# Twelve of sixteen attention batches in a run-time loop of two batches each, instead of written out

### What does this kernel compute?

```python
def _L0_cond_ref(x, mask, Wq, Wo):          # x (16, 512, 1024), mask (16, 1024) of 0/1
    NH = 8
    NEG = -1e+30
    B, D, T = x.shape
    dk = D // NH
    scale = 1.0 / jnp.sqrt(jnp.asarray(dk, x.dtype))
    xt = jnp.transpose(x, (0, 2, 1))
    q = xt @ Wq.T
    qh = q.reshape(B, T, NH, dk).transpose(0, 2, 1, 3)
    scores = scale * jnp.einsum('bhqd,bhkd->bhqk', qh, qh)
    cmask = mask[:, None, None, :]
    rmask = mask[:, None, :, None]
    logits = (scores * cmask + (1.0 - cmask) * NEG) * rmask
    attn = jax.nn.softmax(logits, axis=-1)
    ctx = jnp.einsum('bhqk,bhkd->bhqd', attn, qh)
    ctx = ctx.transpose(0, 2, 1, 3).reshape(B, T, D)
    out = ctx @ Wo.T
    return jnp.transpose(out, (0, 2, 1))
x = x + _L0_cond_ref(x, cond_2048, L0_cond_Wq, L0_cond_Wo)
```

### What does the change do?

The 14 middle batches were a Python loop, written out 14 times on each engine. After the change, batches 1 and 14 are written out, and batches 2 to 13 are six passes of a run-time loop, whose body holds two batches. Inside the body `b` is a register, so every wait value that grows with the batch number is worked out from it while the kernel runs; the buffer parity (0, 1) stays a constant. This holds for each of the five engines, which all call this function. `at_least`, which leaves out a wait on zero or less, always waits where the value is not a constant. The order of the work on each engine is the same.

```diff
--- before.py
+++ after.py
@@ -382,8 +382,11 @@
 
             front, first, mid, last, tail_plan = plan
             batch(0, 0, first, False, True)
-            for b in range(1, B - 1):
-                batch(b, b % 2, mid, True, True)
+            batch(1, 1, mid, True, True)
+            with eng.Fori(2, B - 2, 2) as b:
+                batch(b, 0, mid, True, True)
+                batch(b + 1, 1, mid, True, True)
+            batch(B - 2, 0, mid, True, True)
             batch(B - 1, 1, last, True, False)
             tail(tail_plan)
```

### What did one profiled run look like?

How to read it: one execution, slowest core, us unless ns; L and a number is a source line. 1 busy time by engine, 2 the same in 40 slices (tenths; PEclk the granted TensorE clock), 3 DMA queues, 4 the chain that set the end, 5 groups by cost and what they waited for, 6 DMA issues and landing times.

```text
span 1781.6 us, 33056 instructions
## 1 busy us (share of the span) xinstructions
PE 1638.1 (92%) x10956; PEld 1252.5 (70%) x10956; DVE 1184.3 (66%) x2704; ACT 856.5 (48%) x2055; POOL 1358.8 (76%) x1165
## 2 busy tenths in 40 slices
PE   6688999999999999989999998999999899999995
PEld 4556777777777777767777777767777677777763
DVE  5347666676767667676676767666676766667673
ACT  1135545463554546455454645545464554546351
POOL 5358787887878788787778878787787877788752
PEclk9679999999999999999999999999999999999997
DMA  3334353443435344353534434353443435344310
GB/s 102 74 81 107 83 138 79 124 103 99 113 86 135 78 125 103 99 119 82 137 76 124 104 99 115 86 136 77 124 104 100 117 83 135 78 120 106 95 49 27
DMA packets 93808, 179.07 MB, mean 101 GB/s; under 512 B 24704, under 2 KB 24832, under 8 KB 93632
## 3 DMA queue, kind: packets, MB, share of 16 engines
q1 hardware_dynamic: 64448, 109.71, 27.1%
q0 software_dynamic: 29184, 67.17, 13.2%
HBM read 36.77 MB, written 33.55 MB: 39 GB/s over the span
## 4 chain that ended last, share of the span: by engine, by line
PE 67%; POOL 12%; issue 9%; DVE 7%; ACT 3%; SPq 0%; DMA 0%; POOLq 0%; ACTq 0%; DVEq 0%
PE misc L1099 20%; PE ctx_psum L1066 15%; PE max_scores L1038 8%; PE scores L1053 8%; PE scores L1056 6%; POOL small_Pacc L554 5%; PE misc L1157 4%; POOL small_xg L488 3%; PE misc L1125 3%; DVE small_mxp L842 3%; ACT small_Pt L712 3%; POOL small_xsum L542 2%; POOL small_idx_cur L481 1%; PE misc L1111 1%; PE misc L1147 1%
## 5 line engine op out<-in xcount | busy, mean ns | idle before, releaser
L842 DVE TENSOR_REDUCE small_mxp<-max_scores 108x1 f32<-108x270 f32 x1280 | 538.8, 435 | 389.2 <-PE max_scores L1038 344.3
L712 ACT ACTIVATE small_Pt<-scores,small_kbias 108x270 f32<-108x270 f32 x1280 | 553.0, 485 | 451.0 <-PE scores L1056 368.8
L554 POOL TENSOR_TENSOR small_Pacc<-small_Pacc,small_Pt 108x540 f32<-108x540 f32 x384 | 534.4, 1392 | 149.6 <-ACT small_Pt L712 141.9
L1038 PE MATMUL max_scores<-small_ops 128*108 128x270 f32 x1280 | 401.4, 332 | 41.1 <-DVE small_mxp L842 36.1
L1066 PE MATMUL ctx_psum<-small_Pt,small_V 108*64 108x270 f32 x2560 | 318.5, 396 | 0.0
L872 DVE RECIPROCAL small_rsum<-small_rsum 128x67 f32<-128x67 f32 (+1 forms) x512 | 241.2, 534 | 115.3 <-ACT small_rsum L658 96.0
L1053 PE MATMUL scores<-small_ops 128*108 128x270 f32 x1280 | 307.0, 306 | 10.1 <-ACT small_Pt L712 8.2
L1038 PEld LDWEIGHTS max_scores<-small_ops 128*108 128x108 f32 x1280 | 220.2, 175 | 128.4 <-issue 59.2
L1056 PE MATMUL scores<-small_ops 128*108 128x270 f32 x1280 | 266.9, 290 | 0.0
L1066 PEld LDWEIGHTS ctx_psum<-small_Pt,small_V 108*64 108x64 f32 x2560 | 191.0, 139 | 107.1 <-issue 5.5
L488 POOL DMA_INDIRECT small_xg<-x_rows,small_idx_cur x160 | 162.9, 1018 | 103.6 <-POOL small_idx_cur L481 44.1
(11 more groups left out here) (106 smaller groups left out, 2242.7 us busy)
## 6 DMA issues: line engine op xcount, KB each, us to landing
small_ops<-small_H SPq DMA_DIRECT2D x512, 135.0 KB
small_ops<-small_L SPq DMA_DIRECT2D x256, 135.0 KB
small_xg<-x_rows,small_idx_cur POOLq DMA_INDIRECT x160
out_rows<-small_xg,small_idx_cur POOLq DMA_INDIRECT x160, 3.2
small_ops<-small_mrow SPq DMA_DIRECT2D x128, 2.1 KB
wq_sb<-wq SPq DMA_DIRECT2D x1, 1024.0 KB, 5.5
woT_sb<-woT SPq DMA_DIRECT2D x1, 1024.0 KB, 8.1
wqT_sb<-wqT SPq DMA_DIRECT2D x1, 1024.0 KB, 10.1
```

Of the source, the lines that this page charges most:

```text
L554: nc.gpsimd.tensor_tensor(acc, other, t["Pt"][:R, p0], ALU.add).then_inc(pacc_step, 1)
L712: nc.scalar.activation(t["Pt"][:R, (NT * h + k) % f.NP, half, :], ST[(2 * (NT * h + k) + half) % 3][:R, 0:H], ACT.Exp, bias=t["kbias"][:R, ...
L842: nc.vector.tensor_reduce(t["mxp"][:R, h % 2, m // 2, m % 2:m % 2 + 1], MX[m % 2][:R, 0:H], AX.X, ALU.max).then_inc(mx_red, 1)
L1038: nc.tensor.matmul(MX[m % 2][:R, 0:H], ops[:, OPA, tile_cols(m // 2)], ops[:, OPB, half_cols(m % 2)], start=True, stop=True).then_inc(mx_r ...
```

### What were the times without the change?

| | before |
|---|---|
| median of 3 runs (lowest, highest) | 1786.23 us (1783.31, 1787.72) |
| the profiled execution: time, span | 1783.31 us, 1781.6 us |
| TensorE (PE) busy | 1638.1 us, 92% |
| weight loads (PEld) busy | 1252.5 us, 70% |
| GpSimd (POOL) busy | 1358.8 us, 76% |
| VectorE (DVE) busy | 1184.3 us, 66% |
| ScalarE (ACT) busy | 856.5 us, 48% |
| mean granted TensorE clock | 0.965 of full speed |
| share of PE / POOL / issue / DVE / ACT in the chain that ended last | 67% / 12% / 9% / 7% / 3% |

### What did the forecast say?

TensorE was taken to bound the middle batches, busy 104 us of 110. 1786 us plus 84 us for register values plus 12 us for loop turns gave about 1880 us, range 1805 to 2000 us.

### Faster or slower?

The edit cost 1.4% of the run time.

| | before | after |
|---|---|---|
| median (lowest, highest) | 1784.77 us (1782.23, 1787.72), 4 runs | 1810.14 us (1807.76, 1812.94), 4 runs |
| profiled execution: span | 1781.6 us | 1809.2 us |
| mean granted TensorE clock | 0.965 | 0.954 |

The ratio after to before is 1.0142, 95% interval 1.0118 to 1.0167: 25 us slower. The forecast was 95 us.

A forecast was written before the change was run, and what follows sets the result against it.

The forecast's parts named there:

- 84 us for register arithmetic: Register values ahead of TensorE's waits in the twelve looped batches: 7 us per batch, 84 us in all.
- 93 us: TensorE's sequencer time per middle batch: 700 matmuls at 95 ns, 66 us, plus 27 us of waits; under 109 us.
- the dense places: Where TensorE's waits are dense the sequencer loses: value matmuls 3 to 4 us per batch, steps without a projection about as much.
- far enough ahead to hide all values: TensorE's sequencer runs ahead and hides all register values; the time stays at 1788 us, chance of the same 0.10.
- 12 us for the turns: The batch loop's jumps: 2 us each, taken from 0.41 us idle in the prologue's loop, 12 us for six turns.

### Why was the prediction wrong in size, and right in direction?

**The main cause.** The change costs 25 us (1784.8 to 1810.1 us) because the loop body of two batches is jumped back over five times, and after each such jump VectorE, GpSimd and TensorE get no instruction for 3.0 to 3.8 us. VectorE's share is the main one that reaches the end. With the loop on VectorE alone the kernel took 1815.2 us beside 1783.5; with the loop on all engines but VectorE 1792.1 us. The five batches that hold a jump took 108.0 to 110.0 us against 103.6 to 104.0 before, 27.8 us in sum; the others together did not grow.

**Why VectorE.** TensorE reaches its jump 2.5 us before its queued matmuls end, so about two thirds of its 3.3 us is hidden; the loop on TensorE alone gave 1793.8 us beside 1783.5. VectorE reaches its jump 0.1 us before its work ends and stands for 3.7 us, and the two banks of row maxima that it must empty then stop TensorE for 2.9 us, after 1.0 us in which TensorE stood for its own jump. Then the clock takes its part: once TensorE has stood still it is granted 0.50 (1.2 GHz) for at least four microseconds and starts 19 matmuls in them in place of 35. Over the five batches with a jump TensorE's idle time grew by 14.1 us, and its busy time, with the same matmuls, by 13.7 us. So waits and slower matmuls share the 27.8 us about equally, though the slow clock was not removed by itself in any run.

**That it is the distance of the jump.** Five near jumps on VectorE in a kernel otherwise as before gave 1783.5 us against 1784.2 and 0.42 us of idle time instead of 3.71. So it is not the jump as such. That the engine waits for instructions to be fetched is argued and not shown by a run of its own, but it fits: no record of any kind stands between VectorE's jump and the loop's first register operation 3.7 us later, and the instruction queues moved 229 packets in sum with one turn, 239 with two and 251 with five, for the same amount of work. (With five near jumps on VectorE it was 177, with none 176.) The Trainium skill, "Runtime: NRT & Kernel Launch", section "Instruction fetch mechanics", says that a taken branch whose target is outside the pages held "forces a DMA fetch of the target page before execution can continue"; the 3.7 us beside 0.42 us agree with it.

**The step that failed: 84 us for register arithmetic.** The prediction took 74 ns for each value and some 360 values per batch on TensorE, and let a quarter of that through to the end. Both factors were too big: most operations are simple ones of 32 ns, the fused ones take 46 ns, and the two helpers with the most of them, the wait helper and the value matmuls, hold 2994 in twelve batches, about 250 per batch, some 9 us. And none of it reached the end: with register values in the same twelve batches and a single jump the kernel took 1779.0 us beside 1783.5. The prediction had itself worked out that the sequencer needs less time per batch than the matmuls (93 us; it set this against 109 us, and a batch is 103.6 us long), and then charged the dense places, such as the twenty value matmuls, as if the sequencer had no instructions queued ahead of them. They take as long as before, 2.44 us from the first start to the last end (before, then after):

```profile
699.03 2.44 PE L1066 MATMUL ctx_psum<-small_Pt,small_V 108*64 108x270 f32 x20
702.00 2.44 PE L1069 MATMUL ctx_psum<-small_Pt,small_V 108*64 108x270 f32 x20
```

The rows of the jump show that the sequencer is 2.5 us ahead. The prologue's loop in the kernel before showed it too, in its first pass, which the prediction did not read:

```profile
33.22 4.03 PE L1001 MATMUL scores<-small_hot_tile,small_hot_row 128*108 x40
```

The register operations of this loop begin at 30.2 us, while TensorE still works on other matmuls, and the forty matmuls then follow each other every 4.03 / 40 = 101 ns, in place of the 168 ns of the later passes with the same register operations. (The later passes ran at a granted clock of 0.50 and the matmuls of 95 ns at 1.00, so the 168 ns are not the register operations alone either. In the kernel after, once the queued ones were used up, 7 of these matmuls started per microsecond at 1.00, one every 143 ns or so.)

The prediction's rival, "far enough ahead to hide all values", held for the values.

**The other step: 12 us for the turns.** The prediction counted six turns at 2 us, guessed upward from 0.41 us of the short prologue loop. Five are taken, at 27.8 / 5 = 5.6 us. The short loop was no measure: its jumps go back over some forty matmuls and their records on TensorE last 217 and 240 ns, while each turn of the batch loop goes back over two batches, each with 674 matmuls on TensorE and 166 instructions of engine work on VectorE. What was missed too is that the cost of a turn is set here mainly by VectorE, which has least work queued at its jump, and not by the busiest engine, and that TensorE is at half clock for at least four microseconds after it stood still.

**What stood.** TensorE bounds the batches, no engine work is removed, and the time goes up; the measured time lies in the stated range, near its low end, but for other reasons than the sum's.

**Open.** With one turn the kernel is 0.2% faster than with none (ratio 0.9981, interval 0.9970 to 0.9991): some batches away from the turn take 102.2 us instead of 103.6. Those have a granted clock of 1.00, but the kernel before has batches at 1.00 that take 103.6 us, so the clock alone does not explain it. Nor was it settled why the loop on VectorE alone (ratio 1.0183) came out no cheaper than the loop on all five engines (1.0142), whose intervals just touch; that the stalls of VectorE and TensorE overlap explains why TensorE's adds little, but not a gain. Since other batches can come out shorter with the loop, the 25 us are a net figure. And the distance at which a jump becomes costly was not measured.

### What carries over to other kernels?

In this kernel register values for waits were nearly free, since the sequencer runs ahead of its engine; a far jump back was not, and its price is paid per turn, so a loop is made cheap by few long passes (one turn of six-batch passes cost nothing in total, five turns of two-batch passes 25 us). Look for the cost at the engine whose queue is empty at the jump, here VectorE with 66% busy time, and compare the batches that hold a jump with those that don't before blaming what was added to every batch.

### What did the runs show of the hardware?

- In the changed kernel a taken jump back over two batches leaves VectorE, GpSimd and TensorE without instructions for 3.0 to 3.8 us, ScalarE for 2.3 to 2.7 us, and SyncE for 0.4 us at the first turn. On TensorE it shows as the duration of the branch (3332 ns against 83 ns not taken), on VectorE only as idle time put down to issue (3.71 us) behind a branch record of 73 ns. A near jump on VectorE: 0.42 us.
- TensorE's idle time behind its own jump can be put down to VectorE by the profile. It ends 0.2 to 0.4 us after TensorE's jump record, when the row maxima had already been done.
- Register operations of the waits take 32 ns (simple) and 46 ns (fused) on TensorE's sequencer, simple ones 40 ns on VectorE's; the fused ones of TensorE's prologue loop take 74 ns. The Trainium skill, "Advanced Engine Details and Errata", section "Control Flow Timing", has about 108 ns for a compare-and-branch; the records of the batch loop are 40 to 83 ns, but for TensorE's taken ones of 3.3 us and more, and in TensorE's short prologue loop (kernel before) 76 ns not taken and 217 and 240 ns taken. The measurement decides.
- Around the first turn TensorE's granted clock was 0.69 at 513 to 517 us, where it ran 7 matmuls (29 before), and 0.50 at 517 to 521 us; before the change it was 1.00 in both.
